# Graph network kernel: in the layer of maxima, SyncE fetches one set of rows in 64 itself, and ScalarE issues the stores of the maxima

**Profile.** One profiled execution on the slowest core, in us unless ns is written; L12 is line 12 of the kernel. 1 busy time (PEld: TensorE's weight loads), 2 busy tenths in 40 slices (PEclk: granted clock), 3 DMA queues, 4 the chain that ended last, 5 costly groups with the idle time before them and its releaser, 6 DMA issues. The chain is left out here.

```text
span 10197.9 us, 150658 instructions
## 1 busy us (share of the span) xinstructions
PE 5133.4 (50%) x25833; PEld 4712.4 (46%) x25834; DVE 4069.1 (40%) x6469; ACT 1689.2 (17%) x4546; POOL 7419.4 (73%) x7849
## 2 busy tenths in 40 slices
PE   4455566644445665444445553333333155555655
PEld 3444456544444554444444443333333145544555
DVE  4555522322222443222223332222222566666777
ACT  0111111100000110000000221111111134343455
POOL 7777777677777776777777637777777567777776
PEclk7666667666677776666777756666656576666666
DMA  4222222222222222222222135554555242222222
GB/s 97 55 55 55 59 63 65 57 54 54 54 54 56 65 65 54 54 54 54 54 55 55 45 80 133 131 133 130 133 130 134 68 63 54 54 54 54 54 65 61
DMA packets 831260, 731.13 MB, mean 72 GB/s; under 512 B 392748, under 2 KB 679467, under 8 KB 830411
## 3 DMA queue, kind: packets, MB, share of 16 engines
q0 software_dynamic: 250944, 516.04, 20.8%
q1 hardware_dynamic: 499968, 166.62, 7.1%
q10 hardware_dynamic: 79794, 42.71, 1.4%
HBM read 587.70 MB, written 137.01 MB: 71 GB/s over the span
## 5 line engine op out<-in xcount | busy, mean ns | idle before, releaser
L616 PE MATMUL ps<-ring,onehot 128*128 x18880 | 3671.4, 376 | 3211.2 <-SPq L375 2669.9
L616 PEld LDWEIGHTS ps<-ring,onehot 128*128 128x128 f32 x18880 | 3462.3, 284 | 3401.6 <-issue 3401.4
L546 POOL DMA_INDIRECT ring<-z_rows,idx_ring x1564 | 1475.6, 943 | 661.5 <-issue 476.5
L546 POOL DMA_INDIRECT ring<-wh_rows,idx_ring x1563 | 1475.7, 944 | 578.0 <-issue 473.6
L546 POOL DMA_INDIRECT ring<-x_rows,idx_ring x1539 | 1452.1, 944 | 489.8 <-issue 464.3
L546 POOL DMA_INDIRECT ring<-h_rows,idx_ring x1539 | 1452.3, 944 | 489.1 <-issue 463.6
L546 POOL DMA_INDIRECT ring<-in_x,idx_ring x1539 | 1457.5, 947 | 470.5 <-issue 464.0
L1206 DVE SCALAR_TENSOR_TENSOR onehot<-key,first_node,ps 128x1024 f32<-128x1024 f32 x1180 | 1509.3, 1279 | 683.5 <-issue 656.8
L1218 DVE TENSOR_TENSOR acc<-acc,ps 128x129 f32 x1178 | 337.6, 287 | 3128.3 <-PE ps L616 3088.3
L1665 DVE TENSOR_TENSOR_SCAN work<-onehot,work,ps 128x1024 f32<-128x1024 bf16 x195 | 457.7, 2347 | 1448.1 <-PE ps L619 1448.1
L619 PE MATMUL ps<-ident,ring 128*128 128x128 f32 x1568 | 385.9, 428 | 1202.9 <-SPq L375 1202.9
(11 more groups left out here) (180 smaller groups left out, 3364.6 us busy)
## 6 DMA issues: line engine op xcount, KB each, us to landing
max_rows<-ring SPq DMA_DIRECT2D x392, 256.0 KB, 3.9
onehot<-starts_dram SPq DMA_DIRECT2D x196, 256.0 KB, 3.7
ring<-in_x SPq DMA_DIRECT2D x3072, 0.5 KB
ring<-h_rows SPq DMA_DIRECT2D x3072, 0.5 KB
ring<-x_rows SPq DMA_DIRECT2D x3072, 0.5 KB
ring<-z_rows,idx_ring POOLq DMA_INDIRECT x1564
ring<-wh_rows,idx_ring POOLq DMA_INDIRECT x1563
ring<-in_x,idx_ring POOLq DMA_INDIRECT x1539
```

The lines of the kernel that those rows point to most:

```text
L546: pool.indirect_dma_start(ring[:, r * J + j, 0:cols], None, table[q], bass.IndirectOffsetOnAxis(idx_ring[:, r, j:j + 1], 0)).then_inc(gath ...
L616: return nc.tensor.matmul(o, lhsT, rhs, start=start, stop=stop)
```

**Old kernel.**

| what | value |
|---|---|
| time, median of 3 | 10200.81 us (10198.62 to 10200.98) |
| profiled execution, its time | 10199.66 us |
| its span | 10197.9 us |
| busy share of the span: PE, DVE, ACT, POOL | 50%, 40%, 17%, 73% |
| DMA share, 6100 to 7900 us (EDGE) and 4100 to 5900 us (GIN) | 0.51, 0.21 |
| two places in EDGE where POOL waited for a DMA: z_rows (start), max_rows | 184.7 us once, 0.3 us once |
| max_rows stores (SyncE), issue to landing, median | 3.9 us |
| EDGE's end: last gather ends, turns of that chunk start | 7949.9, 7952.8 us |
| EDGE's end: last copy ends, POOL's next gather starts | 7960.0, 7964.6 us |

**Computes.**

```python
def _L2_gnn_ref(x, W, b, edge_index):
    src, dst = (edge_index[0], edge_index[1])
    x_i = x[dst]
    x_j = x[src]
    feat = jnp.concatenate([x_i, x_j - x_i], axis=-1)
    msg = feat @ W.T + b
    out = jax.ops.segment_max(msg, dst, num_segments=x.shape[0])
    return jnp.where(jnp.isfinite(out), out, 0.0)
...
x = _layernorm(x + _L2_gnn_ref(x, L2_gnn_W, L2_gnn_b, edge_index), axis=-1)
```

**Change tried.** EDGE joins the layers whose every 64th set SyncE fetches. EDGE lays the edges of a chunk out in two halves, so a list of its own (help_src_halves) gives the nodes of that set. TensorE reads that set from the place behind the ring. The stores of the maxima move from SyncE to ScalarE, right behind the copy and, on even chunks, the X block.

```diff
-HELPED = (SAGE1, SAGE2, GIN)
+HELPED = (SAGE1, SAGE2, GIN, EDGE)
...
-            def store_max(r, c):
-                for h in range(HALVES):
-                    at = r * J + h * Q
-                    sp.dma_start(max_rows.rearrange("(c h p q) f -> c h p q f", h=HALVES, p=P, q=Q)[ds(c, 1), h, :, :, :]
-                                 .rearrange("o p q f -> p (o q) f"),
-                                 ring[:, at:at + Q, 0:D]).then_inc(row_stored[r], 16)
-
-            def edge_chunk(c, lap, r, first=False, refill=True):
-
-                announce(EDGE, r, lap)
+            def edge_chunk(c, m, i, slot=None, refill=True, more=True):
+
+                lap, r = 2 * m + i // RING, i % RING
+                helped = slot is not None
+                if helped and i == PAIR - 1:
+                    sp.wait_ge(S["helped"], 16 * P * m + 16 * P * (HELPED.index(EDGE) * PAIRS + 1))
+                    settle(sp)
+                announce(EDGE, r, lap, pair=(m, i // RING) if helped else None)
                 if refill:
                     stage_idx(EDGE, r, c + RING)
-                if not first or r >= 1:
+                if not isinstance(c, int) or c:
                     sp.wait_ge(S["scanned"], c)
                     settle(sp)
                 if refill or r < RING - 1:
                     load_starts((r + 1) % 2, c + 1)
-                if not first or r >= 2:
-                    sp.wait_ge(S["back_copied"], c - 1)
+                if not helped:
+                    return
+                if i == 0:
+                    sp.wait_ge(S["help_here"], 16 * m + 16 * (HELPED.index(EDGE) * PAIRS + 1))
                     settle(sp)
-                    store_max((r - 2) % RING, c - 2)
-
+                if i < len(HELP_BATCHES):
+                    help_rows(EDGE, m, slot, sum(HELP_BATCHES[:i]), HELP_BATCHES[i])
+                if i == len(HELP_BATCHES) - 1 and more:
+                    stage_help(EDGE, m + 1)
...
             def rows_turn(c, r):
                 pe.wait_ge(S["chunks_here"], c + (EDGE * CHUNKS + 1))
                 for j in range(J):
+                    place = r * J + j
+                    if j == J - 1 and c % PAIR == PAIR - 1:
+                        place = HELP_SLOT + c // PAIR % 2
                     last = turn(ps[:, 2 * (r % 2) + j // Q, :].rearrange("f (p q) -> f q p", q=Q)[:, j % Q, :],
-                                ring[:, r * J + j, 0:D])
+                                ring[:, place, 0:D])
...
+            def store_max(c, r):
+                act.wait_ge(S["back_copied"], c + 1)
+                settle(act)
+                for h in range(HALVES):
+                    at = r * J + h * Q
+                    act.dma_start(max_rows.rearrange("(c h p q) f -> c h p q f", h=HALVES, p=P, q=Q)[ds(c, 1), h, :, :, :]
+                                  .rearrange("o p q f -> p (o q) f"),
+                                  ring[:, at:at + Q, 0:D]).then_inc(row_stored[r], 16)
+
...
                     back_copy(lap * RING + r, r)
                     if r % 2 == 0:
                         x2_block(lap * (RING // 2) + r // 2)
+                    store_max(lap * RING + r, r)
```

More of the change, by code:

```diff
@@ L375, in announce, with stage_help @@
                 sp.sem_inc(S["chunks_here"], 1)
-            def stage_help(m):
-                sp.dma_start(help_idx[0:1, :], A["help_src"][ds(m, 1), :]).then_inc(S["help_here"], 16)
+            def stage_help(q, m):
+                frm = A["help_src_halves"] if q == EDGE else A["help_src"]
+                if q == GAT:
+                    frm = col_dram[0:PAIRS * PAIR * CHUNK].rearrange("(m i p j) -> m i p j", i=PAIR, p=P, j=J
+                                                                     )[:, PAIR - 1, :, J - 1]
+                with nc.allow_non_contiguous_dma(reason="one word of every eight in the last layer"):
+                    sp.dma_start(help_idx[0:1, :], frm[ds(m, 1), :]).then_inc(S["help_here"], 16)
             def help_rows(q, m, slot, first, n):
@@ L408, in pair @@
                         if i == len(HELP_BATCHES) - 1 and more:
-                            stage_help(m + 1)
-                stage_help(0)
+                            stage_help(q, m + 1)
+                stage_help(q, 0)
                 with sp.Fori(0, PAIRS // 2 - 1) as i:
@@ L486, in edge_chunk @@
                     load_starts((r + 1) % 2, c + 1)
-                if not first or r >= 2:
-                    sp.wait_ge(S["back_copied"], c - 1)
+                if not helped:
+                    return
+                if i == 0:
+                    sp.wait_ge(S["help_here"], 16 * m + 16 * (HELPED.index(EDGE) * PAIRS + 1))
                     settle(sp)
-                    store_max((r - 2) % RING, c - 2)
+                if i < len(HELP_BATCHES):
+                    help_rows(EDGE, m, slot, sum(HELP_BATCHES[:i]), HELP_BATCHES[i])
+                if i == len(HELP_BATCHES) - 1 and more:
+                    stage_help(EDGE, m + 1)
+            stage_help(EDGE, 0)
             sp.wait_ge(S["hot_free"], 1)
             load_starts(0, 0)
-            for r in range(RING):
[L495 to L503, removed]
+            for c in range(2 * PAIR):
+                edge_chunk(c, c // PAIR, c % PAIR, slot=c // PAIR)
+            with sp.Fori(1, PAIRS // 2 - 1) as n:
+                for i in range(2 * PAIR):
+                    edge_chunk(n * (2 * PAIR) + i, 2 * n + i // PAIR, i % PAIR, slot=i // PAIR)
+            for c in range((PAIRS - 2) * PAIR, PAIRS * PAIR):
+                edge_chunk(c, c // PAIR, c % PAIR, slot=c // PAIR % 2, more=c // PAIR < PAIRS - 1)
+            for r in range(RING):
+                edge_chunk(CHUNKS - RING + r, PAIRS, r, refill=False)
             for r in range(RING):
@@ L1768 @@
             placed(np.concatenate([src, pad])).reshape(CHUNKS, P, J)[PAIR - 1::PAIR, :, J - 1]),
+        "help_src_halves": np.ascontiguousarray(
+            np.concatenate([src, pad]).reshape(CHUNKS, HALVES, P, Q)[PAIR - 1::PAIR, HALVES - 1, :, Q - 1]),
         "src_placed": placed(np.concatenate([src, pad])),
```

**Estimate beforehand.** GpSimd's gathers were taken to bound the kernel in EDGE. Taking away 24 x 1.248 = 29.9 us, with small stalls of some 3 us, it predicted 10,174 us, range 10,168 to 10,206; no fuller sum is given.

**Outcome.** About level: a run takes 0.13% more time than it did.

| | before | after |
|---|---|---|
| time, median of 20 | 10199.04 us (10196.31 to 10201.99) | 10212.76 us (10207.93 to 10217.16) |
| span of the profiled execution | 10197.9 us | 10208.2 us |
| first gather of EDGE starts, last one starts | 5997.5, 7948.9 us | 5996.4, 7961.9 us |
| first gather of GAT starts | 8203.1 us | 8213.8 us |

The ratio is 1.0013, with a 95% interval of 1.0007 to 1.0019: slower, by 13.7 us. The profiled executions differ by 10.3 us, and GAT's first gather stands 10.7 us later; the loss is made before it, in EDGE.

What follows compares the result with a forecast made beforehand.

Steps and rivals of the forecast that it cites:

- What GpSimd gains: GpSimd's gathers in EDGE: 24 taken away at 1.248 us each, moving the kernel's end by 29.9 us.
- From the late announcement to the next gather: From the sixth chunk's turns, through copy and stores of the fifth's maxima, to GpSimd's next gather: 9.8 us.
- Over the five batches of 20 it falls 5.8 us behind: SyncE in a pair's five chunks with 20 rows: 11.15 us each against 9.98 for eight gathers, 5.8 us lag.
- And then catches up, since the whole pair costs it about 75.5 us: SyncE over a whole pair in EDGE: about 75.5 us against GpSimd's 78.6, so its lag is made up.
- The loop is then 78.2 us, under 78.6: Loop from SyncE's lag through stores to gathers: 55.8 + 9.8 + 9.98 + 2.6 = 78.2 us, under GpSimd's 78.6.
- The way to the other side: EDGE's rows issue 5% slower, the loop grows 2 to 3 us a pair, GpSimd waits: 10,215 us; slower had 0.13.

**Why the prediction was wrong.**

**The main cause.** The help takes 24 gathers, 29.9 us, from GpSimd in EDGE, but gives SyncE, for every eight chunks (a pair), work and waits of 79.8 us, longer than the 78.6 us that GpSimd needs for its 63 gathers. Chunks are announced late, their maxima are stored late, and GpSimd waits for the places in the ring: about 45 us of new idle time in the layer against 29.9 saved, 13.7 us slower at the end. With the load of the starts moved from SyncE to ScalarE, all transfers kept, the idle time was gone and the kernel took 10170.1 us, 28.9 us under the kernel before.

**What GpSimd gains: right.** The forecast was 24 x 1.248 = 29.9 us if nothing waits. The version with the starts loads moved gave 28.9 us, and gathers stood 1.248 us apart in it.

**From the late announcement to the next gather: right.** The forecast took 9.8 us from the start of the sixth chunk's turns, through the copy and the stores of the fifth chunk's maxima, to GpSimd's next gather, and over the 18 pairs in which that gather was late it was 9.8 us (4.9 to the first store's issue, 4.9 from there to the gather).

**"Over the five batches of 20 it falls 5.8 us behind": failed.** That was the forecast for SyncE. In the changed kernel the sixth chunk's turns started 10.6 us after the issue of its last gather ended, in the kernel before 1.7: a lag of 9.0 us. Two things were missed. A chunk with 20 rows took SyncE 11.3 us, not 11.15, and the first a little more, so that five batches added 6.9 us. And the pair did not begin on time: at its first chunk the turns were already 2.0 us late.

**"And then catches up, since the whole pair costs it about 75.5 us": failed, and this step carries the miss.** A pair took 80.6 us on average, and SyncE waited for gathers in only 0.8 of them. Its own work was about 77.7 us, 2.2 more than forecast; the other 2.1 us were waits that the sum had left out. One, 1.4 us, is for the last rows of the helped set, which have only just been issued when the eighth chunk is to be announced. The other, 0.7 us, is for the scan of the eighth chunk, which frees a buffer for the starts and can begin only once that chunk is announced: SyncE waits for work that its own lateness has delayed. Together 79.8 us stood against 78.6.

Three things in the trace lengthen SyncE's work beyond what GIN's chunks and the loads of the starts would give. After the jump back of its loop, once in two pairs, SyncE stood still for 3.3 us, 1.7 us a pair; in GIN it was 2.5 us, so this layer has at least 0.4 us a pair more. The first load of a list in a pair took 2.1 us on average, where the others of 20 words took 1.4: 0.7 us. And the rows were issued 0.429 us apart on average against 0.423 in GIN, 0.8 us over 128 rows. The forecast gives no terms for its 75.5, so whether it counted the jump at all, and with that the exact split of the 2.2 us, stays open. Without the jump the loop would be about 78.1 us, an estimate from 79.8 - 1.7; no run took it out.

**"The loop is then 78.2 us, under 78.6": failed.** From the first chunk's turns to the sixth's 55.8 us were forecast and 57.3 measured (mean of 23 pairs); from there to the next pair's first gather 9.8 and 10.0; from that gather to its chunk's turns 9.98 + 2.6 = 12.6 and 13.3. The last term counts one interval between gathers twice (in the kernel before, where nothing is late, it is 11.35 us), and it leaves out that SyncE itself is late there. Together 80.6 us. A margin of 0.4 us was taken for a reason to expect a gain, with small stalls of 3 us in all, where the terms were not known to 0.4 us; the stalls were 45 us.

**Sum against lag.** With the same rows in batches of 16, 16, 20, 16, 20, 20 and 20, so later in the pair, the wait at the pair's beginning, 32 us in all, vanished, but the one two chunks later grew from 11 to 27 us, and the kernel took 10192.9 us. A pair took 79.8 us, of which SyncE waited 0.6 for gathers: its own loop was still about 79.2 us, over 78.6. So the lag at the sixth chunk sets where GpSimd waits, and SyncE's sum sets that it must. With only half the rows fetched the kernel took 10166.1 us.

**The way to the other side: near in its number by luck.** The forecast had 10,215 us if issuing a row became 5% slower among this layer's transfers, and the measured time is 10,212.8. GpSimd did wait for the stores, as said there. But the rows were issued only 1.4% further apart on average (0.429 against 0.423 us; the median of a row DMA, 228 ns, is the same), 0.8 of the 2 to 3 us a pair. Moving the stores alone to ScalarE left the time as it was (10197.8 us), and with all transfers in their queues but the rows later in the pair 20 us came back, so the added traffic is not what costs. The Trainium skill, "DMA: Bandwidth & Descriptors", section "Rules for kernel authors", says that spreading DMAs over several issuing engines gains no bandwidth and saves only the issuers' time. This case agrees: the stores moved alone gained nothing, and the stores put back on a loaded SyncE cost 450 us over the changed kernel (10662.8 us), 18.8 us a pair.

What stays open: what SyncE does in the 3.3 us after the jump back, and why the first list load of a pair was often longer. In the nine pairs right behind the jump it took 2.0 to 2.8 us; of the other fifteen, ten took 1.4 to 1.65 us and five 1.9 to 2.9, so the jump is not the only reason. List loads right behind stores took 2.2 us with the stores on SyncE, but no run separates this.

**What to carry to other kernels.**

When work is moved to an idle engine, add up that engine's whole loop, with every wait that it would then have on its own late output, and compare it with the loop of the engine that is relieved; an idle share read from the kernel before (here 1,242 of 1,800 us of waiting for gathers) is not slack if the new waits hang on the announcements that it makes. Look also at what a longer loop body costs at its jump back. A margin of half a microsecond in a loop of 79 is a coin toss. When it does not fit, shift another small duty of the loaded engine (here one DMA issue a chunk) before giving up the idea; rearranging the same work inside the loop brought back less than half as much.

**What the runs showed of the hardware.**

- A load of a list into SyncE's registers depends on where the list begins. Twenty words from a multiple of four took 1.39 us, 16 words 1.17 and 12 words 0.94; 18 words took 1.59 us from such a place and 3.88 from word 18 or 54, 19 words 4.07 from word 90 or 109; with half the rows, 10 words took 1.13 us from word 20 and 2.27 from word 10. The Trainium skill, "Runtime: NRT & Kernel Launch", section "Instruction fetch mechanics", has about 200 ns a register for loads of registers, on a page that speaks of loads from HBM; the lists here lie in SBUF. The slow ones come to the same (3.88 us / 18 = 216 ns), the others do not: 1.39 us / 20 = 70 ns. Here the measurement decides.
- After the jump back of a loop with sixteen chunks in its body SyncE stood still for 3.3 us in EDGE and 2.5 in GIN; after that of a loop with four chunks, 0.2 us in EDGE before the change.
- Issuing one small row DMA from SyncE takes 0.42 us with its register work in GIN, at a DMA share of 0.21, and 0.43 in EDGE, at 0.51 (mean from one row to the next).
- GpSimd's gathers kept their 1.248 us in every run in which they waited for nothing, with the stores issued by SyncE or by ScalarE.
